# Order of copies around the exponentials in a decoder's cross-attention

## What was changed

On ScalarE, with t = 0, the second turned row is copied ahead of the first burst of exponentials, and the third right behind it. For tiles with t > 0 both halves of the attention output are copied ahead of the last burst, and VectorE takes their low parts ahead of that burst's scaling. With t = 0 VectorE takes the second and third turned rows around the first block transpose, the residual sum between them, and the first scaling after the fourth row. With t = 1 (not in the first group) the left-over keys are turned behind a query product. The values computed are the same.

```diff
@@ -1854,16 +1854,15 @@
                 route_exp(i - 1)
             if turning:
                 xt_copy(i + 1, 0)
+                xt_copy(i + 1, 1)
             if tiled(n + 1):
                 expo(n + 1, 0)
-            if crossing(n):
+            if turning:
+                xt_copy(i + 1, 2)
+            if crossing(n) and not (t == 1 and i):
                 pt_copy(n, 0)
-            if turning:
-                xt_copy(i + 1, 1)
             if tiled(n):
                 pt_copy(n, 2)
-            if turning:
-                xt_copy(i + 1, 2)
             if tiled(n):
                 pt_copy(n, 3)
             if turning:
@@ -1874,6 +1873,7 @@
                 expo(n + 1, 1)
             if t == 1 and i and querying:
                 q_copy(i + 1, 1)
+                pt_copy(n, 0)
             if not deferred(i, t) and not turning and tiled(n - 1):
                 w_copy(n - 1)
             if tiled(n - 2):
@@ -1888,13 +1888,18 @@
                 q_copy(i + 1, 2 * t)
             if quartered(n - 2):
                 keep_parts(n - 2)
-            if tiled(n + 1):
+            early = t > 0 and n > 1
+            if tiled(n + 1) and not early:
                 expo(n + 1, 2)
             if tiled(n):
                 ot_copy(n, 0)
+                if early:
+                    ot_copy(n, 1)
+            if tiled(n + 1) and early:
+                expo(n + 1, 2)
             if deferred(i, t) and tiled(n - 1):
                 w_copy(n - 1)
-            if tiled(n):
+            if tiled(n) and not early:
                 ot_copy(n, 1)
             if turning:
                 q_copy(i + 1, 0)
@@ -2325,12 +2332,12 @@
                 route_gates(i - 1)
             if t == 3 and there(i - 1):
                 route_slots(i - 1)
-            if tiled(n + 1):
+            if turning:
+                add_residual(n - 2)
+                xt_copy(i + 1, 2)
+            if tiled(n + 1) and not turning:
                 scale(n + 1, 0)
-            if turning:
-                xt_copy(i + 1, 1)
-                xt_copy(i + 1, 2)
-            if (t == 0 or t == 1 and i or n in (2, NT - 1)) and tiled(n - 2):
+            if (t == 1 and i or n in (2, NT - 1)) and tiled(n - 2):
                 add_residual(n - 2)
             if n == 2:
                 x_stats(0, 1)
@@ -2343,6 +2350,7 @@
                 x_norm(0, 1)
             if turning:
                 xt_copy(i + 1, 3)
+                scale(n + 1, 0)
                 cross(n, 1)
                 need(dve, s["x2_made"], n - 1)
                 norm_stats("y", n - 1, row(n - 2), EPS1)
@@ -2376,6 +2384,9 @@
                 add_residual(n - 1)
             if t and there(i + 2):
                 x_norm(i, t)
+            if crossing(n) and t > 0:
+                ot_copy(n, 0)
+                ot_copy(n, 1)
             if tiled(n + 1):
                 scale(n + 1, 2)
             if n == NT - 1:
@@ -2386,16 +2397,13 @@
                 ot_copy(n, 0)
                 ot_copy(n, 1)
                 return
-            if tiled(n):
+            if t == 0:
                 ot_copy(n, 0)
-            if not deferred(i, t) and tiled(n):
                 ot_copy(n, 1)
             if t == 2 and there(i - 1):
                 read_counts(i - 1)
             if tiled(n - 2):
                 logits(n - 2)
-            if deferred(i, t) and tiled(n):
-                ot_copy(n, 1)
             if deferred(i, t) and tiled(n - 1) and i < NG - 2 or turning:
                 w_stats(n - 1)
             if t == 1 and there(i - 1):
@@ -2665,6 +2673,7 @@
                     output(n - 1, 6, 8)
             if asked and t == 1 and i:
                 queries(i + 1, 1)
+                turn_p(n, 0)
             if now:
                 turn_p(n, 4)
             if shown:
```

## What the kernel has to compute

```python
q = split_heads(layernorm(x) @ Wq) * scale         # 16 heads of 64
k, v = null key and value + (context @ Wkv)        # 155 keys
attn = softmax(q @ k.T)
out = (attn @ v) @ Wout                            # 1024 -> 512
x = x + (out - mean) * rsqrt(var + eps) * ln_scale + ln_bias
```

## Baseline

| what | value |
|---|---|
| time, median of 3 | 1268.16 us (1268.15 to 1268.73) |
| profiled execution, its own time | 1273.5 us |
| its span | 1271.8 us |
| TensorE (PE) busy in the span | 1227.1 us, 96% |
| VectorE (DVE) busy | 973.5 us, 77% |
| ScalarE (ACT) busy | 633.6 us, 50% |
| a stretch of the cross-attention, 560 to 640 us: PE, DVE, ACT busy | 77.25, 69.83, 43.20 us |
| PE idle before L71 until ACT's copy to b_ws (L1739) | 2.0 us in 6 waits |

### One profiled run, no edit

The page is one execution under the profiler, slowest core; times in us unless marked ns, Lnnn a source line. Parts: engine busy times, 40 slices in busy tenths (PEclk is TensorE's granted clock), DMA queues, the critical chain, the costliest instruction groups (busy, mean ns, idle before and its releaser), DMA issues.

```text
span 1271.8 us, 31121 instructions
## 1 busy us (share of the span) xinstructions
PE 1227.1 (96%) x11916; PEld 981.7 (77%) x11916; DVE 973.5 (77%) x1957; ACT 633.6 (50%) x1814; POOL 401.7 (32%) x477
## 2 busy tenths in 40 slices
PE   9999999999999999999999999999999999999998
PEld 8988677777777777777877778777788876778886
DVE  6649778888786777988888888888887885755563
ACT  4446433443333654546545465455555644555552
POOL 3213444454532111212132121321212231555353
PEclk9999999999999999999999999999999999999999
DMA  8542144444323354747547475575656015554620
GB/s 266 173 140 67 61 159 144 160 157 138 113 88 116 125 118 104 211 111 209 142 138 198 119 206 141 144 189 126 171 144 196 18 60 183 200 169 155 205 84 23
DMA packets 213681, 180.37 MB, mean 142 GB/s; under 512 B 128089, under 2 KB 164977, under 8 KB 213538
## 3 DMA queue, kind: packets, MB, share of 16 engines
q1 hardware_dynamic: 205218, 154.81, 42.4%
q0 software_dynamic: 8320, 23.62, 5.3%
HBM read 111.50 MB, written 70.39 MB: 143 GB/s over the span
## 4 chain that ended last, share of the span: by engine, by line
PE 67%; DVE 18%; DMA 6%; ACT 5%; issue 3%; SPq 1%; POOL 0%; DVEq 0%; POOLq 0%; ACTq 0%
PE bank L71 17%; PE bank L73 15%; PE bank L72 15%; PE bank L2446 4%; PE bank L2474 3%; DVE b_prob L1936 2%; DVE b_neg_top L1925 2%; PE bank L2430 2%; DMA main_probs<-b_prob 2%; PE bank L1306 2%; ACT b_prob L1704 2%; DVE b_pt L1945 2%; PE bank L1276 1%; PE bank L2461 1%; DMA raw<-in_L_xattn_Wkv_dram 1%
## 5 line engine op out<-in xcount | busy, mean ns | idle before, releaser
L1704 ACT ACTIVATE b_prob<-bank,b_neg_top 128x155 f32<-128x155 f32 x496 | 187.7, 414 | 160.3 <-DVE b_neg_top L1925 160.3
L71 PE MATMUL bank<-turned_h,big_h 128*128 128x512 f32 x320 | 130.0, 406 | 3.5 <-ACT wide L1711 2.0
L73 PE MATMUL bank<-turned_h,big_l 128*128 128x512 f32 x320 | 125.3, 392 | 0.0
L72 PE MATMUL bank<-turned_l,big_h 128*128 128x512 f32 x320 | 124.8, 390 | 0.0
L1925 DVE TENSOR_REDUCE b_neg_top<-bank 128x6 f32<-128x930 f32 (+1 forms) x93 | 91.9, 1012 | 33.1 <-PE bank L2446 33.0
L71 PE MATMUL bank<-b_wo_h,b_ot_h 128*128 128x512 f32 x256 | 109.0, 426 | 7.9 <-DVE b_ot_l L1963 5.7
L1704 ACT ACTIVATION_READ_ACCUMULATOR b_prob<-bank,b_neg_top 128x1 f32 x496 | 107.0, 216 | 0.0
L73 PE MATMUL bank<-b_wo_h,b_ot_l 128*128 128x512 f32 x256 | 101.3, 396 | 0.0
L1936 DVE TENSOR_TENSOR b_prob<-b_prob,b_recip 128x930 f32<-128x930 f32 (+1 forms) x93 | 98.1, 1055 | 3.2
L72 PE MATMUL bank<-b_wo_l,b_ot_h 128*128 128x512 f32 x256 | 100.5, 392 | 0.0
L1639 POOL TENSOR_TENSOR b_y_rstd<-b_var,minus_half 128x1 f32<-128x1 f32 x32 | 21.5, 670 | 209.2 <-DVE b_var L1915 209.1
(11 more groups left out here) (362 smaller groups left out, 3293.1 us busy)
## 6 DMA issues: line engine op xcount, KB each, us to landing
b_pt<-main_probs SPq DMA_DIRECT2D x108, 160.0 KB, 3.7
wide<-in_L_ffn_W_dram SPq DMA_DIRECT2D x16, 1024.0 KB, 5.6
main_probs<-b_prob SPq DMA_DIRECT2D x54, 256.0 KB, 2.5
b_pt<-main_probs SPq DMA_DIRECT2D x108, 96.0 KB, 2.4
main_probs<-b_prob SPq DMA_DIRECT2D x27, 384.0 KB, 3.1
slot_rows<-empty_row SPq DMA_DIRECT2D x8, 1032.0 KB, 5.6
a_xr<-in_x_dram SPq DMA_DIRECT2D x32, 256.0 KB, 2.9
x_scratch<-a_xr SPq DMA_DIRECT2D x32, 256.0 KB, 2.4
```

Of the source, the lines that this page charges most:

```text
L71: pe.matmul(out, lh, rh, start=first, stop=False)
L72: pe.matmul(out, lh, rl, start=False, stop=False)
L73: return pe.matmul(out, ll, rh, start=False, stop=last)
L1704: last = act.activation(prob[:, n % 2, j, h:h + 2 * L2 - 1:2], burst_banks(n, b)[:, h, o:o + L2], ACT.Exp, bias=neg_top[:, n % 2, h, j:j + 1],
```

## Measured

Change in run time: +0.38%.

The changed kernel took 1273.57 us, the kernel before 1268.21 us (medians of 20 runs each; before 1265.53 to 1274.82, after 1268.58 to 1279.03). The ratio is 1.0038, 95% interval 1.0023 to 1.0053: by that ratio slower by 4.8 us (2.9 to 6.7). The profiled execution took 1274.23 us, its span is 1272.5 us.

A forecast was written before the change was run, and what follows sets the result against it. TensorE was taken to bound the cross-attention. About 0.25 us lost per group (1.5 us in six) plus 2.5 us once at the closing tile made 4 us; with part swallowed by slack, 1271.5 us was forecast, range 1263 to 1280 us.

The forecast's parts named there:

- Three waits of TensorE: Cross-attention: waits before the fourth turned row, an output product and a query product removed or mostly removed, 14 us in all.
- the 7.6 us before the fourth turned row: Six groups: TensorE's wait for VectorE's second row (x_low) goes, as that row is moved ahead of the transposes.
- the 2.0 us before a query product: This wait vanishes, since the left-over keys' turn now stands between the query product and the copy it needs.
- the halves of a group's third tile: End of a group's third tile: earlier halves remove most of the 5.5 us wait before an output product, some 0.7 us each.
- the prediction's 14 us for all of them: Wins at the three TensorE waits together: about 2.3 us a group, 14 us in all.
- The stall before the output product: After a group's last tile: the output product needs the copy of w_bank, now behind the burst, and starts about 2.0 us later.
- VectorE's delay: Turning tile: scaling and statistics slip on a nearly full VectorE, so its halves and the next output come about 1.3 us later.
- The closing tile: First closing tile: it turns probabilities now scaled about 2.5 us later, costing 2.5 us once.
- the sum per group: Per group: 1.3 us lost by the turning tile's end, 0.3 and 0.7 won next: about +0.25 us, six times 1.5 us.
- 0.3 and 0.7 us: Wins per group in the tiles after the turning tile, set against the 1.3 us lost by then.
- the wins of a group: Wins at TensorE's waits: about 2.3 us a group in the main sum, 2.5 us in the faster case.
- its faster case: VectorE makes up its delay, closing tile has room: wins of 2.5 us outweigh 2.0 a group, about 1265 us; chance faster 0.28.

The follow-up runs named there:

- the good order: The changed kernel with the order of a group's last tile put back on ScalarE and VectorE: 1259.01 us, ratio 0.9919 to the kernel before.

## Afterwards

### Why the prediction was right, and what it missed

It forecast 1271.5 us, 1263 to 1280, slightly slower; measured were 1273.57 us against 1268.21 us before, a ratio of 1.0038.

**The main cause.** The loss is the new order of each group's last tile: both halves of the attention output ahead of the last burst of exponentials on ScalarE, and of its scaling on VectorE. With that order alone put back the kernel took 1259.0 us, 10.3 us less than the kernel before by the ratio (0.9919) where the whole change is 4.8 us more; that order alone, put into the kernel before, took 1287.5 us against 1269.9. The halves wait for the values, the burst does not; so ScalarE stands idle for 4.11 us where the burst ran before, and ScalarE's copy of the finished output product out of its bank (the copy of w_bank) and VectorE's scaling and statistics come 2 us or more later, counted from the first half.

**The wins came as said, but not as one sum.** Three waits of TensorE were to go: the 7.6 us before the fourth turned row and the 2.0 us before a query product vanished, and no output product waits for the halves of a group's third tile any more. They do not add up when taken one by one: with only the order of the turned rows changed the kernel became only 1.7 us faster, as 4.6 of the 7.6 us came back before the next tile's output product, which waits for VectorE. It took the other parts with it to make 10 us; the prediction's 14 us for all of them were too many by four even so.

**The stall before the output product** was forecast at 2.0 us more a group, and that is what it was: the wait rose from 0.33 to 2.37 us, 14.2 us in six, for the reason given: the copy of w_bank stands behind the burst in ScalarE's queue. The Trainium skill, in "TensorE: Matmul & The Clock Gate", section "Architectural detail: the array is 16× 32×32, not 1× 128×128", says that ScalarE and VectorE take their queues strictly in order; the trace agrees, as the copy started at 589.26 us, behind the last operation of the burst, while its input had been ready since about 587.3 us (the second half, which waits for the same output product, started at 587.31 us).

**VectorE's delay** was forecast too, with 1.3 us a group lost by the output product behind the turning tile (the group's first tile, in which the next group's rows are turned). From the last part of the output product before the stall to the one behind the turning tile TensorE took 21.57 us in one group, against 20.24 in the kernel before, so 1.33 us were lost: 2.0 us at the stall, less 0.7 us won in the turning tile, where the wait for the fourth row went and 0.56 us for the halves came. This step held in its sum, but VectorE's weight was underrated. The prediction made the copy the first cause and VectorE a consequence. With the copy alone moved ahead of the burst, the stalls fell from 14.2 to 2.1 us and the kernel still took 1272.9 us: VectorE began the output row's statistics 4.49 us after the first half, against 1.83 us in the good order, and TensorE waited for it at the turned rows instead (5.7 and 4.1 us). TensorE's stretch to behind the turning tile took 21.5 us in most groups, against 21.6 with the late copy and 19.5 with the good order. With only VectorE's order kept and ScalarE's put back the kernel took 1266.1 us, 7 us more than with both put back. So the late copy hid a delay of VectorE that was about as long; VectorE's order put back with the copy left late was not run.

**The closing tile** (the first of the last group) was put at 2.5 us; one wait of 2.23 us was there, but not before the turn of probabilities that were scaled late, as the prediction had it. It was before the scores, whose banks the late exponentials still read.

**The step that failed is the sum per group**, 0.25 us lost in each of six, from waits alone. Its loss came out as put, but the wins behind it were put too small: 0.3 and 0.7 us were forecast for the next two tiles, about 0.5 us were measured on average in the one and 0.9 us in the other (in the five groups where it had a wait to lose), and 1.4 us more once at the first group's third tile (18.86 us against 20.30). And a term was missing, the clock. In the profile of the changed kernel two of the six long stalls are followed by some 3 us at half clock, 1.2 GHz, at about 1.5 us each (13.67 and 13.47 us from one copy of w_bank to the next, against 12.05 to 12.07 us in the other four groups); in the kernel before none was in that stretch. Of the 3.5 us that the changed kernel's cross-attention took longer in the profiles, 3.0 are these, 2.15 the closing tile, and the groups without them were 1.7 us quicker by this estimate, where the prediction had them 1.5 us slower. The sign of the sum was wrong without the clock, and the clock made up for it: two misses of about 3 us cancelled, and that the forecast came within 2.1 us of the measured time is to that extent luck.

The mean granted clock over the runs (as a share of 2.4 GHz) fell from 0.998 to 0.994, so this was no chance of one profile. How many such stretches each timed run had was not seen, and their share of the 4.8 us stays an estimate, but it is large: the changed kernel's runs at a mean clock of 0.997 or 0.998 had a median of 1270.1 us, those of the kernel before at the same clock 1269.9 us.

Two of the prediction's sums don't close: the wins of a group are 2.3 us in one place and 2.5 in another, which makes its faster case about 1.2 us too fast, and 1.3 less 0.3 and 0.7 is 0.3, not 0.25, which would add 0.3 us to the forecast.

### What to carry to other kernels

A copy is not made earlier by putting it ahead of work that was already running while the copy's input was being made. On an engine that takes its queue in order, as ScalarE did here, ask for each reordered pair which one's input is ready first. Where two engines pass the same late work on, moving one item back can bring little, as the other engine's delay takes its place (14.2 us of stalls became 2.1 here, and the ratio to the kernel before went from 1.0038 to 1.0021 only, within the noise); put the whole order back once, then one engine at a time. A win at one wait of a chain with a second nearly full engine is real only once that engine's next wait is shorter too.

### What the runs showed of the hardware

A stall of 2.37 or 2.38 us in a TensorE that was otherwise kept busy was followed by 1.2 GHz in some cases and not in others: two of six in the changed kernel, four of six with only the last tile's order changed. In the kernel before, a wait of 2.23 us that ended at 1032.76 us was followed by a granted clock of 0.50 (1033.80 to 1037.00 us). In one case of the changed kernel (748.92 us) TensorE first ran 1.2 us at the full 2.4 GHz after the stall; in another (827.80 us) the clock was at half level when it resumed. The half-clock stretches lasted some 3 us, and the 128x512 products went from one every 0.23 us to one every 0.43 us. The same stall in the changed kernel thus cost 2.4 or about 3.9 us.
